# Four tiles to a step in the histogram and place stages of a four-layer graph network

### Which function is being tuned?

```python
# layer 0: maximum of the destinations' rows over the edges of each source
agg = segment_max(H[dst], src, num_segments=N)
deg = segment_sum(ones, src, num_segments=N)
out = concat([H, where(deg > 0, agg, 0)]) @ W.T + b
# layer 1 (layers 2 and 3 likewise): message per edge, sum at the destination
h = silu(concat([x[src], x[dst], edge_attr_50]) @ W1 + b1)
aggregated = segment_sum(h @ W2 + b2, dst, num_segments=N)
# layer 3 picks one of two weights by edge_type_2
```

### What does the change do?

The histogram makes its one-hot rows of source keys for four tiles with one operation each and holds a source table for each of the four tiles of a group; destinations are counted by block alone. The place stage takes four tiles to a step, ranks destinations by block alone, and keeps running tables for destinations in PSUM (`psG[:, 512:]`). Places are used as they stand (row number = place), so records and sorted rows lie in memory tile after tile; GpSimd only issues transfers there. The number of edges that end in each node is summed in the send stage.

```diff
 def count_phase(nc, S, a):
@@ gpsimd
-                for k in range(1, G):
-                    last = pool.tensor_scalar(ohs[b][:, k, P:], S.iota_b[:, 0:HI], hi[b][:, k - 1:k], None, ALU.is_equal)
+                for k in range(2):
+                    last = pool.tensor_scalar(ohd[b][:, 2 + k, :], S.iota_b[:, 0:HI], hi[b][:, k:k + 1], None, ALU.is_equal)
@@ vector
-                for k in range(G):
-                    t = bass.ds(g * G + k, 1)
-                    v.tensor_scalar(ohd[b][:, k, 0:P], S.iota_b[:], S.lo[:, t, 1], None, ALU.is_equal)
-                    if k > 1:
-                        v.tensor_scalar(ohs[b][:, k, 0:P], S.iota_b[:], S.lo[:, t, 0], None, ALU.is_equal)
-                    last = v.tensor_scalar(ohd[b][:, k, P:], iota_k[:], kind[:, t], None, ALU.is_equal)
+                for out, w, key in ((ohls, P, S.lo_b), (ohhs, HI, S.hi_b)):
+                    last = v.tensor_tensor(out[b][:], S.iota_b[:, 0:w].rearrange("p (k n) -> p k n", k=1).to_broadcast([P, G, w]),
+                                           over(key[:, 0, bass.ds(g * G, G)], G, w), ALU.is_equal)
@@ tensor
-                    pe.matmul(psD[:, 0:2 * HI], ohd[b][:, k, 0:P], ohd[b][:, k, P:], start=False, stop=False,
...
-                    last = pe.matmul(psS[:, 0:HI], ohs[b][:, k, 0:P], ohs[b][:, k, P:], start=False, stop=False,
...
+                    pe.matmul(psS[:, k * HI:(k + 1) * HI], ohls[b][:, k, :], ohhs[b][:, k, :], start=False, stop=False,
...
+                pe.matmul(psD[b % 2][:, 0:G * HI], ones_b[:], ohd[b][:].rearrange("p k h -> p (k h)"), start=False,
...
 def place_phase(nc, S, a):
+        DEEP, G, NH = 8, 4, 4
@@ gpsimd (its copies into the record go to ScalarE, its compares to VectorE)
+            def step(s, g, b, r):
+                pool.wait_ge(s_ef[b], (r + 1) * 48)
+                pool.wait_ge(s_place[b], r + 1)
+                pool.sem_inc(s_turn, 1)
+                for k in range(G):
+                    pool.indirect_dma_start(S.records[:], bass.IndirectOffsetOnAxis(ap=place[b][:, k:k + 1], axis=0),
...
@@ vector
+                if s == 0:
+                    o, n = before(b, r, NH, DEEP)
+                    wait(v, s_D[o], n)
+                    v.tensor_tensor(ohlo[b % NH][:], S.iota_b[:].rearrange("p (k n) -> p k n", k=1).to_broadcast([P, G, P]),
+                                    over(S.lo_b[:, 0, t], G, P), ALU.is_equal)
+                    for q in range(2):
+                        last = v.tensor_tensor(ohhi[b % NH][:, q * G:(q + 1) * G, :],
+                                               S.iota_b[:, 0:HI].rearrange("p (k n) -> p k n", k=1).to_broadcast([P, G, HI]),
+                                               over(S.hi_b[:, q, t], G, HI), ALU.is_equal)
                     last.then_inc(s_oh[b], 1)
+                elif s == 1:
+                    v.wait_ge(s_T[b], r + 1)
+                    o, n = two_before(b, r, DEEP)
+                    wait(v, s_G[o], n)
+                    v.tensor_tensor(same[b % 2][:], psK[b % 2][:, :].rearrange("p (k n) -> p k n", k=G),
+                                    over(S.lo_b[:, 0, t], G, P), ALU.is_equal).then_inc(s_same[b], 1)
                 else:
                     v.wait_ge(s_G[b], r + 1)
...
+                    v.tensor_tensor(found[b % 2][:].rearrange("p (q k) h -> p q k h", q=2), now,
+                                    ohhi[b % NH][:].rearrange("p (q k) h -> p q k h", q=2), ALU.mult).then_inc(s_found[b], 1)
+                    v.wait_ge(s_found[b], r + 1)
+                    wait(v, s_sent[b], r * 16 * G)
+                    v.tensor_reduce(pos[b][:], found[b % 2][:], AX.X, ALU.add).then_inc(s_pos[b], 1)
+            runs(GT, [0, 1, 2], DEEP, v, step)
@@ scalar (stages 0 and 3 fill the record, 1 and 2 are the evictions)
+                    act.activation(ohT[b % 2][:], psT[:, 0:G * P], ACT.Copy).then_inc(s_ohT[b], 1)
...
+                    act.activation(seen[b % 2][:], psR[:, 0:W], ACT.Copy).then_inc(s_seen, 1)
...
+            runs(GT, [0, 1, 0, 3], DEEP, act, step)
@@ tensor
+                if s == 0:
...
+                    pe.matmul(psK[b % 2][:, :], S.ident_b[:], S.late[:].rearrange("p k e -> p (k e)"), start=True, stop=False,
...
+                    for k in range(G):
+                        c = slice(k * P, (k + 1) * P)
+                        pe.matmul(psK[b % 2][:, c], lo4[b][:, k:k + 1].to_broadcast([P, P]), S.ident_b[:], start=False,
...
+                        last = pe.transpose(psT[:, c], ohlo[b % NH][:, k, :], S.ident_b[:])
                     last.then_inc(s_T[b], 1)
+                    pe.wait_ge(s_seen, g + 1)
+                    for k in range(G):
+                        last = pe.matmul(psR[:, k * HI:(k + 1) * HI], ohlo[b % NH][:, k, :], ohhi[b % NH][:, k, :],
...
+                elif s == 1:
+                    pe.wait_ge(s_pos[b], r + 1)
+                    pe.matmul(psG[b % 2][:, 512:512 + W], S.lower_b[:],
...
                 else:
...
+                    for k in range(G):
+                        c = slice(k * HI, (k + 1) * HI)
+                        pe.matmul(psG[b % 2][:, c], ohT[b % 2][:, k * P:(k + 1) * P], seen[b % 2][:, c], start=True, stop=False)
+                        pe.matmul(psG[b % 2][:, c], same[b % 2][:, k, :], ohhi[b % NH][:, k, :], start=False, stop=True)
+                    last = pe.matmul(psG[b % 2][:, 512:512 + W], S.upper_b[:],
...
+            runs(GT, [0, 3, 1], DEEP, pe, step)
 def send_phase(nc, S, a):
-        rec = S.records.rearrange("(p j) c -> p j c", p=P)
+        rec = S.records.rearrange("(j p) c -> p j c", p=P)
@@ vector
+                elif s == 3:
+                    v.wait_ge(s_ohT[b], r + 1)
+                    v.tensor_reduce(heard[:, bass.ds(g * G, G)], ohT[b % 2][:], AX.X, ALU.add).then_inc(s_heard, 1)
@@ tensor, behind the loop (ScalarE and SyncE evict and store the sum)
+            for q, bank in enumerate((*psK, *psX)):
+                for j in range(4 * q, min(4 * q + 4, NJ)):
+                    last = pe.transpose(bank[:, (j - 4 * q) * P:(j - 4 * q + 1) * P], heard[:, j * P:(j + 1) * P], S.ident[:])
...
+                last = pe.matmul(psM[0][0:NBLK, 0:P], hotb[:, j, :], heardT[:, j, :], start=(j == 0), stop=(j == NJ - 1))
 def max_phase(nc, S, a):
-        by_src = S.by_src.rearrange("(p j) c -> p j c", p=P)
-        running = S.running.rearrange("(p j) d -> p j d", p=P)
+        by_src = S.by_src.rearrange("(g p k) c -> p g k c", p=P, k=W)
+        running = S.running.rearrange("(g p k) d -> p g k d", p=P, k=W)
@@ tensor
-                        c = slice(k * P, (k + 1) * P)
+                        c = slice(k, W * P, W)
                         pe.transpose(ps_x[b % 2][:, c], row[b][:, k, :], S.ident[:])
...
-                        last = pe.transpose(ps_o[b % 2][:, c], run[b][:, c], S.ident[:])
+                        last = pe.transpose(ps_o[b % 2][:, c], run[b][:, k:W * P:W], S.ident[:])
```

More of the change, by code:

```diff
@@ L28 @@
 FAR = 1 << 20
-FARPOS = float(1 << 26)
+FARPOS = float(1 << 20)
 NB = 4
@@ L108, in block, with pair_stats, over @@
         return self.ctx.enter_context(self.nc.Block())
+UN = 4
+UNITS = [(4 * u, min(4, NBLK - 4 * u)) for u in range(-(-NBLK // UN))]
+NU = len(UNITS)
+def pair_stats(v, st, y, b0, n):
+    for p in range(n // 2):
+        last = v.bn_stats(st[:, b0 // 2 + p, :], y[:, 2 * p:2 * p + 2, :].rearrange("p k d -> p d k"))
+    return last
+def over(x, n, d):
+    return x.rearrange("p (k a) -> p k a", a=1).to_broadcast([P, n, d])
 def count_phase(nc, S, a):
@@ L118, in count_phase @@
         types = ph.sb("types", [P, TE], I32)
+        dst_key = ph.sb("dst_key", [P, TE], I32)
         f0 = ph.sb("f0", [P, TE])
[L120 to L127, removed]
+        f1 = ph.sb("f1", [P, TE])
+        hi_d = ph.sb("hi_d", [P, TE])
+        ti = ph.sbs("ti", 2, [P, TE], I32)
+        ohls = ph.sbs("ohls", NB, [P, G, P], BF16)
+        ohhs = ph.sbs("ohhs", NB, [P, G, HI], BF16)
+        ohd = ph.sbs("ohd", NB, [P, G, HI], BF16)
+        dist = ph.sbs("dist", NB, [P, 2, HI], BF16)
+        hi = ph.sbs("hi", NB, [P, 2])
+        cnt = ph.sb("cnt", [P, G, HI])
+        tot8 = ph.sb("tot8", [P, 2 * G, HI])
+        both = ph.sb("both", [P, 2, HI])
         ones = ph.sb("ones", [P, P])
+        ones_b = ph.sb("ones_b", [P, P], BF16)
         onec = ph.sb("onec", [P, NBLK])
@@ L136, in count_phase @@
         cmp = ph.sb("cmp", [P, NT])
[L137 to L142, removed]
+        en = ph.sb("en", [P, 2, NBLK])
+        marki = ph.sb("marki", [P, 5, NBLK], I32)
+        psD = [ph.bank(f"psD{k}") for k in range(2)]
+        psS = ph.bank("psS")
         psA, psB, psC = ph.bank("psA"), ph.bank("psB"), ph.bank("psC")
         s_const, s_load, s_key, s_tmpl = ph.sem("s_const"), ph.sem("s_load"), ph.sem("s_key"), ph.sem("s_tmpl")
-        s_pad, s_fill, s_x, s_xpad = ph.sem("s_pad"), ph.sem("s_fill"), ph.sem("s_x"), ph.sem("s_xpad")
+        s_pad, s_fill, s_x = ph.sem("s_pad"), ph.sem("s_fill"), ph.sem("s_x")
```

(216 more changed lines are left out.)

361 lines of the change are left out of this document (109 added, 252 removed).

### What does the profiler show before the change?

How to read it: one execution, slowest core, us unless ns; L and a number is a source line. 1 busy time by engine, 2 the same in 40 slices (tenths; PEclk the granted TensorE clock), 3 DMA queues, 4 the chain that set the end, 5 groups by cost and what they waited for, 6 DMA issues and landing times. The chain is left out here.

```text
span 14911.0 us, 317575 instructions
## 1 busy us (share of the span) xinstructions
PE 10187.6 (68%) x64292; PEld 8251.8 (55%) x64293; DVE 9717.2 (65%) x42350; ACT 4868.6 (33%) x13902; POOL 10479.9 (70%) x15049
## 2 busy tenths in 40 slices
PE   5566766666655555588899999987777778444444
PEld 3456665666544444466788888864444457333333
DVE  9999999999822222376677777746777773443334
ACT  8932222222211111165333333334555543100001
POOL 9988888888877777645455556526777770677775
PEclk9999999999955555699999999998999987555555
DMA  4011111111122222387566666642222231222223
GB/s 176 0 26 32 32 32 32 31 32 32 32 76 75 75 74 74 96 294 249 169 182 181 181 181 183 180 105 53 56 56 56 56 52 25 57 52 52 52 52 56
DMA packets 1863264, 1307.37 MB, mean 88 GB/s; under 512 B 1283023, under 2 KB 1614799, under 8 KB 1863170
## 3 DMA queue, kind: packets, MB, share of 16 engines
q1 hardware_dynamic: 1538882, 605.03, 16.9%
q0 software_dynamic: 324288, 701.18, 16.9%
HBM read 939.12 MB, written 372.93 MB: 88 GB/s over the span
## 5 line engine op out<-in xcount | busy, mean ns | idle before, releaser
L1112 POOL DMA_INDIRECT edge_fs<-tab_a,edge_ix x1664 | 1577.1, 948 | 1163.0 <-DVE edge_ix L1209 902.3
L2058 POOL DMA_INDIRECT edge_ys<-tab,edge_ix x1664 | 1582.9, 951 | 910.1 <-issue 506.9
L646 POOL DMA_INDIRECT by_src<-send_row,send_pl x1664 | 1660.6, 998 | 515.2 <-issue 507.0
L1604 POOL DMA_INDIRECT edge_sv<-tab,edge_ix x1664 | 1616.3, 971 | 556.8 <-issue 430.9
L482 POOL DMA_INDIRECT records<-place_pl,place_place x1568 | 1610.1, 1027 | 395.8 <-issue 395.8
L2102 PE MATMUL edge_psA<-edge_ys,edge_oh 128*128 128x128 f32 x3328 | 861.3, 440 | 1265.8 <-DMA edge_ys<-tab,edge_ix 1244.5
L2102 PEld LDWEIGHTS edge_psA<-edge_ys,edge_oh 128*128 128x128 f32 x3328 | 741.0, 328 | 1386.2 <-issue 1178.0
L1719 PE MATMUL edge_psA<-edge_oh,edge_m 128*128 128x128 f32 x6656 | 939.1, 300 | 596.7 <-DVE edge_m L1700 596.5
L1719 PEld LDWEIGHTS edge_psA<-edge_oh,edge_m 128*128 128x128 f32 x6656 | 857.5, 208 | 667.4 <-DVE agg L1659 646.3
L576 PE MATMUL place_psK<-ident,place_kc 128*128 128x128 f32 x6272 | 1175.2, 310 | 0.0
L1256 PE MATMUL edge_psH<-edge_fd,edge_ohT 128*128 128x256 f32 x3328 | 1055.2, 399 | 123.1 <-issue 63.0
(11 more groups left out here) (333 smaller groups left out, 29592.3 us busy)
## 6 DMA issues: line engine op xcount, KB each, us to landing
edge_fd<-tab_b SPq DMA_DIRECT2D x1664, 128.0 KB
max_row<-by_src SPq DMA_DIRECT2D x392, 256.0 KB, 4.2
running<-max_back POOLq DMA_DIRECT2D x392, 256.0 KB
records<-count_tmpl SPq DMA_DIRECT2D x64, 858.0 KB, 17.3
send_pl<-records SPq DMA_DIRECT2D x416, 132.0 KB, 2.1
edge_pl<-records SPq DMA_DIRECT2D x832, 50.0 KB
place_pl<-in_edge_attr SPq DMA_DIRECT2D x781, 50.0 KB
by_src<-send_row,send_pl POOLq DMA_INDIRECT x1664, 2.2
```

Source lines behind the costliest of these rows:

```text
L646: pool.indirect_dma_start(S.by_src[:], bass.IndirectOffsetOnAxis(ap=at, axis=0), row[b][:, k, :], None, bounds_check=bound, oob_is_err=Fal ...
L1112: pool.indirect_dma_start(rows[b % len(rows)][:, k, :], None, table[:], bass.IndirectOffsetOnAxis(ap=ix[b][:, k:k + 1], axis=0)).then_inc( ...
L1604: pool.indirect_dma_start(sv[b % NSV][:, k, :], None, S.tab_2[:], bass.IndirectOffsetOnAxis(ap=ix[b % NSV][:, k:k + 1], axis=0)).then_inc( ...
L2058: pool.indirect_dma_start(ys[b][:, k, :], None, table, bass.IndirectOffsetOnAxis(ap=ix[b][:, k:k + 1], axis=0)).then_inc(s_got[b], 16)
```

### How long did it take before?

| what | value |
|---|---|
| time, median of 3 runs (lowest, highest) | 14887.67 us (14856.93, 14897.51) |
| the profiled execution, its own time | 14912.64 us |
| the profiled execution, its span | 14911.0 us |
| VectorE (DVE) busy | 9717.2 us, 65% |
| GpSimd (POOL) busy | 10479.9 us, 70% |
| TensorE (PE) busy | 10187.6 us, 68% |
| ScalarE (ACT) busy | 4868.6 us, 33% |

### Did it help?

Run time went down by 7.7%.

The changed kernel takes 13738.79 us (median of 8 runs, 13729.7 to 13741.36) where the kernel before took 14892.59 us on the same chip (8 runs, 14848.55 to 14906.73): ratio 0.9229, 95% interval 0.9218 to 0.924, 1154 us less.

What follows compares the result with a forecast made beforehand. The prediction took GpSimd's transfers to bound the place stage, VectorE close behind. From 14888 us it took 1170 (place) and 195 (histogram) and added 20 (degree sum): 13,540 us, range 13,340 to 13,820.

Steps and rivals of the forecast that it cites:

- Place, forecast 5.3 us a group and 1170 us saved: Place stage: GpSimd only issues transfers and becomes the limit at 5.3 us a group, 2080 us for 392, saving 1170 us.
- GpSimd has slack there: Place stage before the change: GpSimd was said to have slack, a transfer taking 1.03 us of it.
- Narrow operations pay mostly a fixed cost: VectorE, place stage: 280 ns plus 0.92 ns an element, so six wide operations make 4.8 us, about 5 us with pauses.
- Histogram, forecast 1.45 us a group and 195 us saved: Histogram: GpSimd keeps two compares, 1.30 us, VectorE has 751 + 644 ns; 1.45 us a group, 570 us, saving 195 us.
- Send, forecast +20 us: Behind the send stage: the degree sum is exposed, about 20 us; its 512-wide reduction hides behind GpSimd's 5.2 us.
- The other layout I take as neutral: Records and sorted rows: their other layout was taken to cost and save nothing.
- The forecast's rival: VectorE, place and histogram: an operand broadcast over columns halves its rate; about 15,050 us in total, chance of slower 0.03.

### Why was the prediction right in time and where its steps were off?

The main cause of the gain is that in the place stage, which fell from 3270 to 2103 us, GpSimd now does nothing but issue the scattered transfers, while VectorE was relieved enough to keep up. Four transfers set the 5.31 us of a group of four tiles, where two steps of two tiles took 8.3 us. With only GpSimd's four compares and a copy of keys per group put back, the stage took 3030 us: 928 of the 1167 us that it had gained were gone, with VectorE busy 49%. Before the change GpSimd had no slack in that stage, as its busy time of 1000 to 2600 us (the last of the five engines) and the idle time between its transfers (us in total, times, longest) show:

```profile
1000.00:2600.00 1600.00, 1101.47 (x9247) 972.55 (x9247) 1477.72 (x10788) 447.37 (x1156) 1407.98 (x3081) 0.97 0.19 32
```

```profile
POOL records L482 <- issue: 192.0, 771, 1.7
```

- **Place, forecast 5.3 us a group and 1170 us saved.** 5.31 us and 1167 us were measured. The forecast took the pace from the send stage, where GpSimd issued 1.30 us apart and did nothing else; the traces then showed 1.33 us. VectorE, forecast close behind, was busy 4.1 of the 5.31 us.
- **"GpSimd has slack there" was wrong.** Before the change 1408 us of work and 192 us of gaps between issues filled 1600 us of that stage. The forecast did not rest on this step, since it took the pace after the change from GpSimd's transfers. GpSimd and VectorE (92% busy) were both full, and relieving VectorE alone could pay little: with the compares back on GpSimd, but its copies into the records still gone, a group took 7.7 us and 239 us were left of the 1167 us. That VectorE also had to be relieved is argued from the trace and not tried: its 7.7 us of busy time per four tiles before would have held the group there.
- **"Narrow operations pay mostly a fixed cost" was mis-sized.** The estimate, 280 ns and 0.92 ns an element, came from instruction spans, and those overlap: in the trace after the change a wide compare starts 82 ns before the span of the one in front has ended. Forecast were 4.8 us of VectorE work a group; the spans of the wide operations added up to 4.5 us and their busy time to 4.1 us, and with the three compares split into twelve narrow ones it was 4.4 us. Splitting them did not lengthen the stage: it took 2023 us in place of 2103 us, since a transfer fell from 1025 to 973 ns. So the wide compares are not what the stage gained from; the other merged operations were not split.
- **Histogram, forecast 1.45 us a group and 195 us saved; it was 1.75 us and 77 us.** The step that failed is the unchanged price of GpSimd's compare: forecast 650 ns, measured 871 ns of its time (897 ns by its span). A VectorE operation with two inputs in SBUF holds GpSimd's compare off: the 522 compares that overlap one took 1078 ns on average, the 262 that overlap none 530 ns. With one of the inputs read from PSUM in float32, and nothing else changed, the compare took 535 ns, a group 1.14 us, and the stage ended 238 us earlier. This agrees with the Trainium skill, SBUF — State Buffer, section "Who interferes with whom": a VectorE instruction with two SBUF inputs contends with a GpSimd instruction that reads SBUF. The same section infers that such an operation leaves GpSimd's transfer issue alone; here, in the place stage, the transfers that overlap a wide compare of 396 elements took 1165 ns and the others 972 ns, and without the wide compares they were 52 ns shorter on average, so the measurement decides against that. Which part of the issue is held was not tried apart. The forecast's 1.45 us a group, VectorE's two operations, was too high as well: the 1.14 us above is less than their two spans together, 692 and 560 ns.
- **Send, forecast +20 us; +21 us came, by coincidence.** The sum of degrees behind the loop was thought to be exposed. It is not: from the start of the last transfer to the first load of the next stage it is 10.1 us before and after. Instead a transfer takes 1010 in place of 998 ns, which over 1664 of them is 20 us. The longer ones stand beside one VectorE operation that both kernels have, a compare of 128x1568 elements: the transfers that overlap it took 1173 ns on average before (205 of them) and 1420 ns after (144), all others 973 and 972 ns, those beside the new reduction among them. Why that compare holds them longer after the change was not tried.
- **"The other layout I take as neutral" missed 36 us.** The layout itself cost nothing that the runs show; but the transposes of the max stage, made to touch every fourth column so that the order fits, did. With neighbouring columns, in a kernel that leaves out the right order of the rows at the same amount of work, the stage and the one behind it took 930 us in place of 968 us. The Trainium skill, SBUF — State Buffer, section "Door 1: The DMA port swizzle", says that PSUM access that is not contiguous slows matmuls; the trace agrees: matmuls into every fourth PSUM column took 314 and 275 ns, and 287 and 221 ns into neighbouring ones. The weight load from every fourth SBUF column took 209 ns against 141 ns; how the 36 us divide between the two was not tried.

The histogram's shortfall of 118 us and the max stage's 36 us make up most of the 199 us between the forecast 13,540 us and the measured 13,739 us; another 29 us is that the medians differ by 1154 us and the two profiled executions, from which the stages are read, by 1183 us. The forecast's rival, that an operand broadcast over columns would halve VectorE's rate, did not occur: 512 elements took 692 ns, where 751 ns had been forecast.

### What carries over to other kernels?

When two engines are both full in a loop, price the change for each of them: add the gaps between issues to the busy time before calling any of it slack. Do not add up mean spans of short VectorE instructions as if they excluded each other; the busy time of the stretch is the measure. Where GpSimd shares a loop with VectorE, look at how many of VectorE's inputs lie in SBUF: moving one constant row to PSUM was worth 238 us here, three times what the histogram had gained. The mean of a contended instruction hides two kinds: sort its records by what they overlap on the other engine.

### What did the runs show of the hardware that had not been expected?

- GpSimd's compare of 99 elements took 526 ns at least and 1458 ns at most in the changed histogram, where VectorE's operations have two inputs in SBUF, and 535 ns on average with one VectorE input in PSUM; VectorE's own operations hardly moved (747 to 692 ns and 560 to 560 ns).
- The issue of a scattered transfer depends a little on VectorE too: 1025 ns beside wide compares from SBUF, 973 ns beside narrow ones with one tensor input. One tensor input is no safeguard by itself: beside the send stage's compare of 128x1568 elements, which has one, a transfer took 1173 ns before the change and 1420 ns after.
- TensorE's granted clock in the place stage went from 0.97 to 0.79 on average, between its two levels of 1.2 and 2.4 GHz, as the engine's busy share went from 69% to 63%, and was 0.61 at 59% with GpSimd's compares back; a float32 matmul of 99 columns took 290, 359 and 442 ns. In these stretches GpSimd set the pace and waited for no product of TensorE's.
